# A first tile begun at 9 gathered fields in place of 17, with its pairs in five blocks

**Trace summary.** One profiled execution on the slowest core, in us unless ns is written; L12 is line 12 of the kernel. 1 busy time (PEld: TensorE's weight loads), 2 busy tenths in 40 slices (PEclk: granted clock), 3 DMA queues, 4 the chain that ended last, 5 costly groups with the idle time before them and its releaser, 6 DMA issues.

```text
span 626.3 us, 11735 instructions
## 1 busy us (share of the span) xinstructions
PE 601.2 (96%) x4689; PEld 436.5 (70%) x4689; DVE 570.2 (91%) x364; ACT 515.8 (82%) x621; POOL 229.4 (37%) x143
## 2 busy tenths in 40 slices
PE   2599999999999999999999999999999999999998
PEld 1267888877776777777766777777766777765765
DVE  4299999999999999999999999999999999999943
ACT  2389999999898988978899889978898878788641
POOL 6785788856888558888000000000000000000000
PEclk9989999999999999999999999999999999999999
DMA  2113111131113332121302000010002511002200
GB/s 63 50 30 121 58 36 30 36 116 59 35 31 110 104 116 65 38 71 30 140 2 77 22 22 23 22 43 1 2 0 77 157 43 43 22 2 86 63 37 13
DMA packets 44234, 32.81 MB, mean 52 GB/s; under 512 B 22867, under 2 KB 40534, under 8 KB 43670
## 3 DMA queue, kind: packets, MB, share of 16 engines
q1 hardware_dynamic: 39382, 15.03, 9.4%
q0 software_dynamic: 4800, 17.05, 8.2%
HBM read 20.98 MB, written 11.08 MB: 51 GB/s over the span
## 4 chain that ended last, share of the span: by engine, by line
PE 71%; issue 13%; DVE 12%; POOL 2%; ACT 1%; DMA 1%; DVEq 0%; ACTq 0%
PE pp L811 31%; PE pp L796 17%; PE pp L842 14%; DVE low L437 8%; PE pp L852 3%; POOL rows L353 2%; DVE prod L411 2%; PE pp L762 2%; PE pp L885 1%; PE pp L901 1%; DVE zT L462 1%; ACT fm L658 1%; ACT high L650 0%; PE pp L911 0%; PE pp L770 0%
## 5 line engine op out<-in xcount | busy, mean ns | idle before, releaser
L658 ACT ACTIVATE fm<-pp,attn_b_sb 128x512 f32<-128x512 f32 (+6 forms) x384 | 311.0, 852 | 70.8 <-PE pp L811 48.2
L411 DVE TENSOR_TENSOR prod<-emb 128x2112 f32<-128x2112 f32 (+2 forms) x128 | 301.7, 2358 | 29.8 <-ACT emb L596 18.6
L437 DVE TENSOR_TENSOR low<-prod,high 128x1536 fp32r<-128x1536 f32 (+1 forms) x128 | 220.0, 1719 | 5.0 <-ACT high L650 4.0
L369 POOL DMA_INDIRECT rows<-in_tbl_dram,ids_sb x99 | 181.9, 1837 | 51.9 <-issue 29.0
L650 ACT ACTIVATE high<-prod 128x1536 fp32r<-128x1536 f32 (+1 forms) x128 | 188.4, 1472 | 2.7 <-DVE prod L411 2.7
L811 PE MATMUL pp<-high,w_hi 128*128 128x512 f32 (+1 forms) x384 | 170.8, 445 | 0.0
L796 PE MATMUL pp<-prod,wT 128*128 128x288 f32 (+3 forms) x512 | 161.0, 437 | 5.5 <-DVE prod L411 4.3
L811 PE MATMUL pp<-low,w_hi 128*128 128x512 f32 (+1 forms) x384 | 149.7, 390 | 0.3 <-DVE low L437 0.3
L811 PE MATMUL pp<-high,w_lo 128*128 128x512 f32 (+1 forms) x384 | 148.9, 388 | 0.0
L796 PEld LDWEIGHTS pp<-prod,wT 128*128 128x128 f32 x512 | 91.6, 190 | 54.2 <-issue 27.3
L842 PE MATMUL pp<-fm,diag 128*32 128x264 f32 (+2 forms) x2560 | 127.8, 344 | 0.1
(11 more groups left out here) (81 smaller groups left out, 162.2 us busy)
## 6 DMA issues: line engine op xcount, KB each, us to landing
rows_scratch<-rows POOLq DMA_DIRECT2D x4, 2048.0 KB, 7.6
yrows<-rows_scratch SPq DMA_DIRECT2D x29, 256.0 KB
rows<-in_tbl_dram,ids_sb POOLq DMA_INDIRECT x132, 2.9
square_scratch<-square SPq DMA_DIRECT2D x4, 528.0 KB, 2.7
ymat<-square_scratch SPq DMA_DIRECT2D x116, 16.0 KB
rows<-in_W_top_dram SPq DMA_DIRECT2D x1, 768.0 KB, 5.7
emb<-rows_scratch SPq DMA_DIRECT2D x1, 768.0 KB, 8.9
square_scratch<-ytmp SPq DMA_DIRECT2D x1, 512.0 KB, 2.8
```

Source lines behind the costliest of these rows:

```text
L369: pool.indirect_dma_start(out=rows[:, f, :], out_offset=None, in_=tables[f], in_offset=bass.IndirectOffsetOnAxis(ap=ids_sb[:, t, f:f + 1], ...
L411: return nc.vector.tensor_tensor(o, a, b, ALU.mult)
L437: nc.vector.tensor_tensor(low[:, s, 0:YBANKS * sh.ycols].rearrange("p (c g i) -> p c g i", c=YBANKS, g=sh.rows), split_pairs(n), high[:, s ...
L658: return nc.scalar.activation(dst, src, ACT.Relu, bias=attn_b_sb[:, 0:1])
```

**Timings so far.**

| what | before |
|---|---|
| time, median of 3 runs | 628.2 us (628.13 to 628.28) |
| the profiled execution's own time | 628.15 us |
| its span in the profile | 626.3 us |
| TensorE matmul (PE) busy | 601.2 us (96%) |
| VectorE (DVE) busy | 570.2 us (91%) |
| ScalarE (ACT) busy | 515.8 us (82%) |
| GpSimd (POOL) busy | 229.4 us (37%) |

**Computes.**

```python
e = jnp.stack([tbl_0[ids[:, 0]], ..., tbl_32[ids[:, 32]]], axis=1)
...
row, col = np.triu_indices(num_fields, k=1)
inner = x[:, row] * x[:, col]
fm = jax.nn.relu(jnp.einsum('bpd,ad->bpa', inner, attn_W) + attn_b)
scores = jnp.einsum('ba,bpa->bp', gnn_feature, fm)
attn = jax.nn.softmax(scores, axis=1)
attn_output = jnp.einsum('bp,bpd->bd', attn, inner) * 100.0
...
h = jnp.maximum(h @ W_top1 + b_top1, 0.0)
h = jnp.maximum(h @ W_top2 + b_top2, 0.0)
y = h @ W_top3
```

**Modification.** The first tile's pairs are divided into five blocks with 36 slots in place of 32: a ring of fields 0 to 8 (36 pairs, 32 rows a slot), a ring of fields 8 to 16 together with the cross of 0 to 7 with 9 to 16 (100 pairs, 16 rows a slot), the two crossed blocks as before, and the ring of fields 16 to 32. The two small rings are kept, with their repeated columns, in a buffer that is not in use yet (`emb[2]`). Three groups of fields (9 fields) are transposed ahead of the loop in place of five (17), six in the loop in place of four. The squares are written without clearing and adding: the wrapped part is written first, and the band over it. Sums of weighted products are taken two events at a time.

```diff
+RINGLET = FIELDS // 4 + 1
+TURNS = RINGLET // 2
+SMALL = RINGLET - 1
+FIRST = Shape(8 * QUAD, RINGLET * TURNS, 6, 8)
+SECOND = Shape(4 * QUAD, RINGLET * TURNS + SMALL * SMALL, 14, 24)
+STAGED = RINGLET + TURNS
+SHAPES0 = (FIRST, SECOND, CROSSED, CROSSED, RINGED)
...
-GROUPS0 = ((0, 4), (4, 4), (8, 4), (12, 4), (16, 1), (17, 4), (21, 4), (25, 4), (29, 4))
-BEFORE = 5
+GROUPS0 = ((0, 4), (4, 4), (8, 1), (9, 4), (13, 4), (17, 4), (21, 4), (25, 4), (29, 4))
+STAGES0 = ((0, RINGLET), (4,), (), (STAGED + 1,), (STAGED + 5,), (), (), (), ())
+BEFORE = 3
-P_SLOTS = (2, 3, 5, 7)
-P_REPEAT_SLOTS = (9, 11)
+P_SLOTS = (0, 2, 6, 8, 12, 14)
+P_REPEAT_SLOTS = (17, 19)
...
-            nc.vector.memset(ring0[1][:, :], 0.0).then_inc(s_zero, 1)
-            dve.wait_ge(s_xpose, 1)
-            nc.vector.memset(ring0[0][:, :, :], 0.0).then_inc(s_zero, 1)
...
+                if p == 0:
+                    return pairs(n, 0, True, emb[2], 2 * STAGED, 0, 1, TURNS, RINGLET)
+                if p == 1:
+                    pairs(n, 0, True, emb[2], 2 * STAGED, STAGED, STAGED + 1, TURNS, RINGLET)
+                    return pairs(n, RINGLET * TURNS, False, emb[0], WIDE, 0, SMALL + 1, SMALL, SMALL)
...
                 if n == 0:
-                    dve.wait_ge(s_copied, 1 + BEFORE)
-                    dve.wait_ge(s_emb, REPEATS // 2)
-                elif n == PHASE:
+                    dve.wait_ge(s_stage, 4)
+                elif n == BEGIN0[1]:
+                    dve.wait_ge(s_stage, 7)
+                    dve.wait_ge(s_copied, 6)
...
+                n = j % 2 + 1
+                at, row = YEVENTS * t + j, TILE * t + YROWS * (j - j % 2)
                 dve.wait_ge(s_ymul, at + 1)
-                nc.vector.tensor_reduce(zT[:, TILE * t + row:TILE * t + row + YROWS],
-                                        ytmp[:, at % 2, :].rearrange("p (b i) -> p b i", i=LOWER),
-                                        axis=AX, op=ALU.add).then_inc(s_z, 1)
+                nc.vector.tensor_reduce(zT[:, row:row + n * YROWS],
+                                        ytmp[:, 0:n, :].rearrange("p h (b i) -> p (h b) i", i=LOWER),
+                                        axis=AX, op=ALU.add).then_inc(s_z, n)
...
-                if u > 0:
-                    dve.wait_ge(s_square_out, 16 * u)
-                    nc.vector.memset(wrapped, 0.0).then_inc(s_clear, 1)
...
-                    dve.wait_ge(s_clear, u)
...
-                    scaled(band, expd[:, :].rearrange("p (s i) -> p s i", i=FIELDS)).then_inc(s_band, 1)
-                    dve.wait_ge(s_band, u + 1)
-                    nc.vector.tensor_tensor(wrapped, wrapped, beyond, ALU.add).then_inc(s_square, 1)
+                    dve.wait_ge(s_square_out, 16 * u)
+                    scaled(wrapped, ring_end).then_inc(s_band, 1)
+                    dve.wait_ge(s_band, u)
+                    scaled(band, expd[:, :].rearrange("p (s i) -> p s i", i=FIELDS)).then_inc(s_square, 1)
...
+                for at in STAGES0[g]:
+                    dst = AP(tensor=emb[2], offset=at, ap=[[TILE * WIDE, 128], [2 * STAGED, TILE], [1, n]])
+                    nc.scalar.activation(dst, src, ACT.Copy).then_inc(s_stage, 1)
+                if f == SMALL:
...
+                if f == SMALL + 1:
+                    act.wait_ge(s_stage, 5)
+                    v = emb[2][:, 0:TILE * 2 * STAGED].rearrange("p (b f) -> p b f", f=2 * STAGED)
+                    nc.scalar.activation(v[:, :, STAGED + RINGLET:2 * STAGED], v[:, :, STAGED:STAGED + TURNS], ACT.Copy)\
+                        .then_inc(s_stage, 1)
...
             for g in range(BEFORE):
                 act.wait_ge(s_xpose, g + 2)
                 first_copy(g, XBANKS + g % 2)
-                if g < 2:
-                    first_repeat(0, g, g + 2)
...
                 first_transposes(g, XBANKS + g % 2)
-                if g >= 2:
-                    keep_busy(2 if g == 2 else 1)
+                if g != 1:
+                    keep_busy(2 - g // 2)
```

More of the change, by code:

```diff
@@ L17 @@
 QUADS = TILE // QUAD
-ALL = TILES * QUADS
 BANK = 512
@@ L37 @@
 EASED = Shape(QUAD, PAIRS, 87, 118)
+RINGLET = FIELDS // 4 + 1
+TURNS = RINGLET // 2
+SMALL = RINGLET - 1
 RINGED = Shape(4 * QUAD, RING * HALVES, 20, 32)
 CROSSED = Shape(4 * QUAD, SIDE * HALVES, 16, 32)
[L40 to L44, removed]
+FIRST = Shape(8 * QUAD, RINGLET * TURNS, 6, 8)
+SECOND = Shape(4 * QUAD, RINGLET * TURNS + SMALL * SMALL, 14, 24)
+STAGED = RINGLET + TURNS
+SHAPES0 = (FIRST, SECOND, CROSSED, CROSSED, RINGED)
+BEGIN0 = tuple(sum(TILE // s.rows for s in SHAPES0[:p]) for p in range(len(SHAPES0) + 1))
+COLS0 = tuple(sum(s.pairs for s in SHAPES0[:p]) for p in range(len(SHAPES0)))
+SLOTS0 = BEGIN0[-1]
+ALL = SLOTS0 + (TILES - 1) * QUADS
+SLOT_COLS = max(s.rows * s.pairs for s in (FULL, EASED) + SHAPES0)
+SPLIT_COLS = YBANKS * max(s.ycols for s in (FULL, EASED) + SHAPES0)
 AHEAD = 2
@@ L68 @@
 YLOADS = 1 + STACK
-X_SLOTS = (tuple(10 + 2 * j for j in range(XEVENTS)),) + (tuple(6 + 2 * j for j in range(XEVENTS)),) * (TILES - 2) + ((),)
-REPEAT_SLOTS = ((19, 21, 23, 25),) + ((13, 15, 17, 19),) * (TILES - 2) + ((),)
+X_SLOTS = (tuple(16 + 2 * j for j in range(XEVENTS)),) + (tuple(6 + 2 * j for j in range(XEVENTS)),) * (TILES - 2) + ((),)
+REPEAT_SLOTS = ((25, 27, 29, 31),) + ((13, 15, 17, 19),) * (TILES - 2) + ((),)
 CUT = 20
@@ L79 @@
 STRIP_COLS = 32 * (STRIP + 1)
-STRIPS0 = QUADS // 2
+STRIPS0 = TILE // STRIP * len(SHAPES0)
 STRIPS = STRIPS0 + (TILES - 1) * (TILE // STRIP)
 SQUARE = FIELDS * FIELDS
+SQUARE0_COLS = (LOWER + HALVES) * LOWER + 8
 TAIL = TILE - CUT * QUAD
@@ L113, in field_attention_tower @@
         rows = sb("rows", [128, FIELDS, DIM])
-        emb = [sb(f"emb{i}", [128, TILE * (WIDE0 if i == 0 else WIDE)]) for i in range(3)]
+        emb = [sb(f"emb{i}", [128, TILE * WIDE]) for i in range(3)]
         prod = sb("prod", [128, AHEAD, SLOT_COLS])
@@ L127, in field_attention_tower @@
         attn_b_sb = sb("attn_b_sb", [128, 1])
-        scores = sb("scores", [128, PAIRS])
-        expd = sb("expd", [128, PAIRS])
+        soft = sb("soft", [128, 2 * PAIRS])
+        expd, scores = soft[:, 0:PAIRS], soft[:, PAIRS:2 * PAIRS]
         neg_max = sb("neg_max", [128, 1])
@@ L135, in field_attention_tower @@
         ymat = sb("ymat", [STACKED, 2 * YSTACKS, STACKED])
-        ytmp = sb("ytmp", [128, 2, YROWS * LOWER])
+        ytmp_all = sb("ytmp", [128, SQUARE0_COLS])
+        ytmp = ytmp_all[:, 0:2 * YROWS * LOWER].rearrange("p (h n) -> p h n", h=2)
         zT = sb("zT", [128, BATCH])
@@ L146, in field_attention_tower @@
         tail_tmp = prod[:, :, :].rearrange("p a n -> p (a n)")
-        ring0 = (gnn_sb, zT)
-        square0 = ytmp[:, :, :].rearrange("p h n -> p (h n)")
+        square0 = ytmp_all[:, 0:LOWER * LOWER]
         rows_flat = rows[:, :, :].rearrange("p f d -> p (f d)")
@@ L153, in field_attention_tower @@
         h2 = fm[:, :, :].rearrange("p a n -> p (a n)")[:, 4 * BATCH:6 * BATCH]
-        y_sb = ytmp[0:1, :, :].rearrange("p h n -> p (h n)")[:, 0:BATCH]
+        y_sb = ytmp_all[0:1, 0:BATCH]
         w3_row = scores[:, 0:HID2]
@@ L167, in field_attention_tower @@
         s_field = [sem(f"s_field{i}") for i in range(XEVENTS)]
+        s_stage = sem("s_stage")
         s_rows_out = sem("s_rows_out")
@@ L187, in field_attention_tower @@
         s_inv = sem("s_inv")
-        s_clear = sem("s_clear")
         s_band = sem("s_band")
@@ L233, in y_event, with place, begin, phase @@
             return t - 1 + at // YEVENTS, at % YEVENTS
+        def place(n):
+            return (0, n) if n < SLOTS0 else (1 + (n - SLOTS0) // QUADS, (n - SLOTS0) % QUADS)
+        def begin(t):
+            return SLOTS0 + (t - 1) * QUADS if t else 0
+        def phase(n):
+            return next(p for p in range(len(SHAPES0)) if n < BEGIN0[p + 1])
         def shape(n):
-            t, k = n // QUADS, n % QUADS
+            t, k = place(n)
             if t == 0:
-                return CROSSED if PHASE <= n < 3 * PHASE else RINGED
+                return SHAPES0[phase(n)]
             return EASED if k in SOFTMAX_SLOTS or (t == TILES - 1 and k >= CUT) else FULL
         def row_of(n):
-            return QUAD * (n % QUADS) if n >= QUADS else RINGED.rows * (n % PHASE)
+            t, k = place(n)
+            return QUAD * k if t else shape(n).rows * (n - BEGIN0[phase(n)])
         def strip_of(n):
-            return n // 2 if n < QUADS else STRIPS0 + (n - QUADS) // (STRIP // QUAD)
+            if n < SLOTS0:
+                return (TILE * phase(n) + row_of(n)) // STRIP
+            return STRIPS0 + (n - SLOTS0) // (STRIP // QUAD)
+        def strip_slots(q):
+            of = [n for n in range(ALL) if strip_of(n) == q]
+            return of[0], of[-1] + 1
         def strip_begin(q):
-            return q if q < STRIPS0 else STRIPS0 + (q - STRIPS0) * (STRIP // QUAD // 2)
+            return strip_slots(q)[0] // 2
         def strip_end(q):
-            return strip_begin(q + 1)
```

(153 more changed lines are left out.)

**Effect.** The edit saved 0.74% of the run time.

The changed kernel takes 623.3 us (median of 6, 622.38 to 623.79) against 628.2 us before (median of 6): 0.9926 of the time, interval 0.9915 to 0.9936, so 4.9 us less.

A forecast was written before the change was run, and what follows sets the result against it. The prediction took TensorE as the bound almost throughout: 11 us won by the earlier start, 8 us paid for scores, net -3, and another -1 on VectorE, about 4 us less, 624.2 us, range 621.5 to 627.2.

The forecast's parts named there:

- eight gathers at 1.25 us and a first product half as long, 11 us: Kernel start: nine fields needed before the first product, 10.0 us earlier, product about 1.1 us shorter; TensorE begins near 18.4 us.
- The price of the extra score pass: TensorE, first ring's 136 pairs scored in two passes: 128 added rows at 2.00 us per 32 cost 8.0 us.
- Little idle time: TensorE after the early start: about 10 us of small blocks to do before field 16 is needed, so few waits.
- field 16, which the second block needs, land near 24.5 us: Gathers at the start: field 16 lands near 24.5 us, with about 10 us of TensorE work before it is needed.
- TensorE alone bounds this stretch: Whole kernel: bound by TensorE almost from its first product to its last score, so time is won at the start.
- VectorE's savings: VectorE, close behind TensorE later on: no clearing, no 0.62 us fold and paired sums give another 1 us less.
- The other side: Start of the kernel: low-clock gaps and ScalarE's added copies end the time, 5 us lost, 629 us; chance of slower 0.08.
- gaps at TensorE's low clock: TensorE in the small blocks: gaps at low clock, four direct records 2.00 us against 1.34 later; part of 5 us lost.
- the copies that ScalarE makes into the small rings: ScalarE at the start: added staging copies delay the second block; with the clock gaps, 5 us lost.

**Why the prediction was right.**

**The main cause: the loop begins 10.9 us earlier.** The kernel took 623.3 us in place of 628.2 because the first products need 9 gathered fields in place of 17: TensorE's first direct matmul moved from 29.55 to 18.66 us. With that alone taken back (the five blocks begun at 17 fields) the kernel took 629.75 us, 6.4 us more than the changed kernel and 1.7 us more than the one before; between executions with the same mean granted clock (0.997) the step is 5.9 us, 628.89 against 623.02. The prediction's step "eight gathers at 1.25 us and a first product half as long, 11 us" held to 0.1 us: the first product started 9.75 us earlier (10.0 predicted), and the gap from there to the matmul was 1.14 us shorter (1.1 predicted).

**The price of the extra score pass was oversized.** The prediction added 8.0 us, taking 31 ns a record whatever the columns. The records of 36 columns came every 14.5 ns (128 in 1.86 us), those of 100 columns every 23.6 ns (64 in 1.51 us), those of 136 columns every 31 ns. Up to the same point the scores took 10.9 us in place of 8.0: 2.9 us more, of which 1.3 us is a pause. The kernel before could have told it: in the later tiles 32 score records of 264 columns took 1.92 us to the next matmul, 60 ns each, so the time already went with the columns:

```profile
181.45 1.99 PE L842 MATMUL pp<-fm,diag 128*32 128x264 f32 x32
183.37 1.45 PE L796 MATMUL pp<-prod,wT 128*128 128x348 f32 x4
```

**"Little idle time" was wrong.** From its first direct matmul to the third crossed slot TensorE stood 3.2 us waiting, against 1.0 us before: 1.7 us for the relu of small slots (0.77, 0.63 and 0.28), 0.2 us for gathered rows and 1.4 us for the second block's products (0.58 and 0.78). The prediction had field 16, which the second block needs, land near 24.5 us. Its gather started only at 25.57 us, 2.2 us later than eight steps of 1.25 us behind the gather at 13.37 us, as two gathers on the way took 2.03 us each beside running products, and TensorE had its rows at 28.17 us. The first product of the second block started only at 30.29 us, though the ring of 17 had begun at 26.91 us before. For the first slots of that block VectorE then sets the pace: 3.27 us a slot from product to product, where TensorE needs 3.20 us (two slots from 54.42 to 60.82). From 40.78 to 68.33 us TensorE waited no more. That TensorE alone bounds this stretch was the wrong premise: with 112 of 128 score records of two slots left out VectorE worked through the block without a gap, 25.84 us in place of 26.88, and the kernel took 622.89 us, hardly less than 623.3 (in the traced execution the block's first product also came 0.87 us later).

**The sum came out by luck, since errors of opposite sign met.** Scores +2.9 us, waits +2.2, one more group of transposes of gathered rows +0.8 (five groups in 2.2 us, four in 1.4), less 0.1 on the direct and split matmuls (33.4 us against 33.5), make the 5.8 us given back of 10.9. The prediction had 8 of 11, all of it scores, and a further 1 us won on VectorE that did not come.

**VectorE's savings brought nothing that the runs can tell.** The prediction gave them 1 us. With clearing and folding put back for tiles 1 to 3, and the single sums, VectorE was busy 3.0 us longer and the kernel took 623.06 us, the same. At the end of the last softmax the two scalings take 1.22 us, where scaling and fold took 1.40: 0.18 us on the closing path.

**The other side did not come.** The prediction feared gaps at TensorE's low clock and the copies that ScalarE makes into the small rings. The low clock was there, the granted clock being 0.53 to 0.61 from 20 to 24 us, but the kernel before had it too, and longer: 0.50 from 30 to 36 us. The direct and split matmuls took no longer in the changed kernel, so the clock cannot have taken much from the lead. ScalarE was busy 8.6 of the 10 us from 20 to 30; no run shows what its copies alone cost.

Open is what holds the second block's first product. In one execution TensorE waited 1.91 us for field 16; in another, with the gathers nearly free, it reached the transposes late, after 4 us at half the clock. Several things end there within 2 us of each other.

**What to carry to other kernels.**

An early start is worth its lead minus what the smaller first pieces cost and minus the wait for the next data: count the next piece's data, what the early work does to the transfers that bring it, and the pace of every engine behind it, not only the first piece. A short matmul's price is to be read from rows of two lengths before one of them is taken as a floor. An engine that is 91% busy can still have free time in the stages where its work is saved; put the work back and time it before a saving is credited.

**What was not expected of the hardware.**

A gather that GpSimd issues while a VectorE product runs waits for the product's end: issued at 20.91 and 23.24 us, two took 2.03 us each, ending 0.82 us after the products that had started at 20.76 and 23.09; a gather issued at 17.12 us, just ahead of a product, took 0.95. The chain of gathers moves back by that much: these two cases lie ahead of field 16. The Trainium skill, "SBUF — State Buffer", section "Who interferes with whom", says that a VectorE instruction with two inputs in SBUF contends with a GpSimd instruction that reads SBUF; the trace agrees, 2.03 us against 0.95. The same section infers that such a product leaves the making of descriptors for a transfer alone; here the gathers were held up, and the measurement decides.

Score records of 36 columns, spread over four groups of 32 output partitions, came every 14.5 ns, and every 11.6 ns in the run begun at 17 fields. A float32 matmul leaves two records, so that is 29 and 23 ns a matmul. The Trainium skill, "TensorE: Matmul & The Clock Gate", section "Wait — 56ns, not 53.3ns?", gives about 25 ns from start to start as the floor of small matmuls. Counted by matmul the 29 ns agrees and the 23 ns lies a little below; counted by record both lie below, and the measurement decides.

Behind 245 such records in two batches TensorE paused 1.30 us with nothing to wait for in the profile (0.71 us with VectorE's savings taken back, 0.47 with its work on two slots left out, 0.46 in the run begun at 17 fields, none where 112 of the records were left out). The cause was not tried.

TensorE's granted clock fell to about half, 1.2 of 2.4 GHz, at different places in executions with the same start: from 20 to 24 us in the changed kernel, behind 10 us in which TensorE was busy 6.5; from 28 to 32 us (0.59 and 0.56) where scores were left out, behind 6 us in which it was busy 3.5. It also varied between executions of one program: begun at 17 fields, five executions with a mean granted clock of 0.997 took 628.57 to 629.19 us and five at 0.986 to 0.992 took 630.30 to 632.41.
